# Graph network kernel: two of the eight window loads of a source block are begun by ACT instead of SP

## The chip, the cores and the metric

One core of one Trainium2 chip runs the whole program. The metric is the time of one execution on the device in microseconds (us); less is better. Engines are called as the profile calls them: PE (matmul) and PEld (its weight load), DVE (vector), ACT (scalar), POOL (GpSimd) and SP, which only begins DMAs. A q behind the name (SPq, ACTq) marks work of that engine's instruction queue: loads of registers and the beginning of DMAs.

## The reference

Two graph layers over 100,000 nodes with 64 features and 50,000 edges.

```python
h = jnp.maximum(_layernorm(x, axis=-1), 0.0)
x = x + _L0_gnn_ref(h, edge_index, edge_attr_32, u, batch0, W1, b1, W2, b2)
#   seg_sum, seg_max of the edges' attributes by source node, seg_mean = seg_sum / max(cnt, 1)
#   h = relu(concat([seg_sum, seg_max, seg_mean, u[batch]]) @ W1 + b1);  return h @ W2 + b2
h = jnp.maximum(_layernorm(x, axis=-1), 0.0)
x = x + _L1_gnn_ref(h, W, b, src, dst)
#   agg = segment_sum(feat[src], dst);  return relu(agg @ W.T + b)
```

The first layer is keyed by the edges' source nodes, the second by their destination nodes.

## The kernel before

First the 50,000 edges are sorted by source node (DVE and PE, up to about 215 us). Then comes the **source stage**: 98 blocks of 512 sorted edges. For a block, POOL gathers the attributes (four indirect DMAs), ACT scales them (`scale_attr`), PE turns them (`turn_attr`), DVE scans them into running sums and maxima (`scans`), PE multiplies by W1 (`layer1`), ACT applies the ReLU (`hidden`), PE multiplies by W2 (`layer2`). The result is stored as a block of 512 records of 98 words in DRAM: ACT writes the upper part (`upper`) and the middle one (`middle`), DVE the rest (`remainder`, `lower`), and ACT begins the store (`store_rec`).

A second half of the same stage adds records to the dense table of nodes. A block of 1024 nodes needs the records of its nodes. They are not at a fixed place: eight **windows** of 112 records each are loaded, each from a row that stands in `start_row`. SP reads the eight rows into registers and begins eight DMAs (`windows`). DVE compares keys and makes one-hot matrices (`relative`, `onehots`), PE multiplies them with the windows (`expand`), DVE adds the node features `din` (`add_dense`), and SP stores `dout`. `din` and `dout` are moved for two blocks at a time, so SP begins one of each in every second block.

The **destination stage** has the same shape, with four loads of 2 x 112 records a block, and gathers of 64 features by POOL.

Each engine has one program in fixed order. The loops of all engines run over the same n, and each part is taken some steps late: the record store of block n - 2 (`SRC_REC`), windows of block n - 5 (`SRC_WIN`), the one-hots of n - 7 (`SRC_HOT`), `expand` of n - 8 and `add_dense` of n - 9. `windows(0, m)` waits until the record block m + 2 (`AHEAD`) has landed in DRAM (`rec_out`), and until `expand` of block m - 4 has freed the buffer (`expanded`, `WRING` = 4).

The loop of ACT, which the change touches:

```python
if valid(n - 1):
    hidden(n - 1)
if n % 2 == 0 and n >= 2 and valid(n + 2):
    load_rows((n + 2) // 2)
if valid(n + 2):
    scale_attr(n + 2)
if valid(n - SRC_REC):
    middle(0, n - SRC_REC)
if valid(n - 1):
    upper(n - 1)
if valid(n - SRC_REC):
    store_rec(0, n - SRC_REC)
```

Of the kernel before, what the change touches and what calls it, by code (L numbers as in the profile page):

```python
# [16 lines left out]
E = 50000  # L17
# [9 lines left out]
BLOCKS = -(-E // BLK)  # L27
# [3 lines left out]
PER = (8, 4)  # L31
WP = 112
WROWS = (WP, 2 * WP)
CONST = (125, 122)
AHEAD = 2
# [14 lines left out]

XRING = 8
HRING = 2
RRING = 4
WRING = 4
ORING = 3

SRC_REC, SRC_WIN, SRC_HOT, SRC_EXP, SRC_ADD, SRC_PUT = 2, 5, 7, 8, 9, 11
# [6 lines left out]
def valid(n):  # L64

    return 0 <= n < BLOCKS


def build(nc, x, src, dst, edge_attr, u, W1, b1, W2, b2, W, b, out):
# [3 lines left out]
    recs = [nc.dram_tensor(f"records{s}", [(BLOCKS + 1) * BLK, REC], F32).ap() for s in range(2)]  # L73

    with ExitStack() as ctx:
        def sb(name, shape, dt=F32):
            return ctx.enter_context(nc.sbuf_tensor(name, shape, dt))
# [4 lines left out]
        def sem(name):  # L82
            return ctx.enter_context(nc.semaphore(name))

        def several(name, k):
            return [sem(f"{name}_{b_}") for b_ in range(k)]
# [25 lines left out]
        limit = [sb(f"limit{s}", [1, GROUPS[s]]) for s in range(2)]  # L112
# [60 lines left out]
        start_row = [sb(f"start_row{s}", [1, GROUPS[s]], I32) for s in range(2)]  # L173
# [11 lines left out]
        hid = [sb(f"hid{b_}", [P, BLK]) for b_ in range(2)]  # L185
        rec = [sb(f"rec{b_}", [P, BT, REC]) for b_ in range(RRING)]
        win = [sb(f"win{b_}", [P, 8, REC]) for b_ in range(WRING)]
        rest = [sb(f"rest{b_}", [P, BT, D]) for b_ in range(2)]
        rel = [sb(f"rel{b_}", [P, 8, 2], BF16) for b_ in range(2)]
        oneh = [[sb(f"oneh{s}_{b_}", [P, 8, UNIT[s]], BF16) for b_ in range(HRING)] for s in range(2)]  # L190
        din = [sb(f"din{b_}", [P, 2, BLK]) for b_ in range(2)]
# [40 lines left out]
        s_tail = sem("tail_filled")  # L232
# [14 lines left out]
        s_preset = sem("windows_preset")  # L247
        s_start = sem("src_starts_ready")
# [5 lines left out]
        upper_ok, rest_ok, middle_ok, lower_ok = sem("upper_ok"), sem("rest_ok"), sem("middle_ok"), sem("lower_ok")  # L254
        rec_out = several("rec_out", RRING)
        win_in = several("win_in", WRING)
        rel_ok, hot_ok, expanded, added = sem("rel_ok"), sem("hot_ok"), sem("expanded"), sem("added")
# [39 lines left out]
        def delta(k):  # L297
            side, n = divmod(k, BLOCKS)
            return p_d[side][n % len(p_d[side])][:, 0:BT * D].rearrange("p (t d) -> p t d", d=D)
# [27 lines left out]
        def _(sp):  # L327
# [44 lines left out]
            def windows(side, m):  # L372

                g = BLOCKS * side + m
                starts = start_row[side][0:1, PER[side] * m:PER[side] * (m + 1)]
                _, at = nc.values_load_multi_w_load_instructions(starts, engines=[mybir.EngineType.SP], min_val=0, max_val=E,  # L376
                                                                 skip_runtime_bounds_check_because="each start is a count of rows, lowered to its limit on the chip")
                for n in range(AHEAD + 1) if m == 0 else [min(m + AHEAD, BLOCKS - 1)]:
                    stored = BLOCKS * side + n
                    sp.wait_ge(rec_out[stored % RRING], 16 * (stored // RRING + 1))  # L380
                if g >= WRING:
                    sp.wait_ge(expanded, g - WRING + 1)
                for q in range(PER[side]):
                    if side == 0:
                        sp.dma_start(win[g % WRING][0:WP, q, :], recs[side][bass.ds(at[q], WP), :]).then_inc(win_in[g % WRING], 16)  # L385
                    else:
                        sp.dma_start(win[g % WRING][0:WP, 2 * q:2 * q + 2, :],  # L387
                                     recs[side][bass.ds(at[q], 2 * WP), :].rearrange("(p a) r -> p a r", a=2)).then_inc(win_in[g % WRING], 16)
# [44 lines left out]
            with sp.Else():  # L433
# [28 lines left out]

                for slot in range(RRING):
                    sp.wait_ge(rec_out[slot], 16 * ((BLOCKS - 1 - slot) // RRING + 1))
                dense(0, x, T)
# [22 lines left out]
        def _(pool):  # L488
# [3 lines left out]
            def link(ins):  # L492
                step[0] += 1
                ins.then_inc(s_pool, 1)
                pool.wait_ge(s_pool, step[0])
# [46 lines left out]
            pool.wait_ge(s_wts, 1)  # L542
            for b_ in range(HRING):
                link(g.tensor_copy(oneh[0][b_][96:P, :, :], mask[0][96:P, 0:1].unsqueeze(2).to_broadcast([P - 96, 8, UNIT[0]])))
# [68 lines left out]
        def _(act):  # L613
            s = nc.scalar
# [22 lines left out]
            def scale_attr(n):  # L637
# [3 lines left out]
                                        scale=share[:, BT * n + t:BT * n + t + 1])  # L641
                last.then_inc(scaled, 1)

            def load_rows(k):

                act.wait_ge(feats_ok, 2 * k - 2)
                for r in range(3):
                    s.dma_start(c_rows[k % 2][FE * r:FE * (r + 1), :],
                                rows_src[r, 2 * BLK * k:2 * BLK * (k + 1)].partition_broadcast(FE)).then_inc(rows_in[k % 2], 16)
# [8 lines left out]
            def upper(k):  # L658
                act.wait_ge(m_ok, k + 1)
                if k >= RRING:  # L660
                    act.wait_ge(rec_out[k % RRING], 16 * (k // RRING))
                s.copy(rec_words[k % RRING][:, :, 0:D], delta(k)).then_inc(upper_ok, 1)
# [24 lines left out]
            from_columns(sx, p_t).then_inc(s_col, 1)  # L687
            act.wait_ge(s_col, 2)
            scale_attr(1)
            for n in range(BLOCKS + SRC_REC):  # L690
                if valid(n - 1):
                    hidden(n - 1)
                if n % 2 == 0 and n >= 2 and valid(n + 2):
# [4 lines that stand above are left out]
                    middle(0, n - SRC_REC)  # L698
                if valid(n - 1):
                    upper(n - 1)  # L700
                if valid(n - SRC_REC):
                    store_rec(0, n - SRC_REC)

# [46 lines left out]
        def _(dve):  # L750
# [362 lines left out]
            def onehots(side, m):  # L1113
                k = BLOCKS * side + m
                if m >= HRING:
                    dve.wait_ge(expanded, k - HRING + 1)
                dve.wait_ge(rel_ok, k + 1)
                half = UNIT[side] // 2
                v.tensor_tensor(oneh[side][m % HRING][0:WP, :, :].rearrange("p s (n i) -> p s n i", i=2),  # L1119
                                node_of[side][0:WP, :].rearrange("p (n i) -> p n i", i=2).unsqueeze(1).to_broadcast([WP, 8, half, 2]),  # L1120
# [162 lines left out]
        def _(pe):  # L1283
# [94 lines left out]
            def expand(side, m):  # L1378
# [6 lines left out]
                if side == 0:  # L1385
                    for s in range(8):
                        for w in range(3):
                            last = mm(to[:, D * s:D * (s + 1)], oneh[0][m % HRING][:, s, :], win_words[k % WRING][:, s, D * w:D * (w + 1)],  # L1388
                                      start=w == 0, stop=w == 2)
# [92 lines left out]
```

## Time and profile before

| | us |
|---|---|
| median of 3 runs | 1418.24 (1415.17 to 1421.8) |
| the profiled execution, its own time | 1411.54 |
| its span, first to last instruction | 1409.5 |
| mean granted clock of PE | 0.712 of full |
| busy: DVE 1027.4, PE 842.4, POOL 807.8, ACT 555.6 | of 1409.5 |
| bytes moved | 254.00 MB, 180 GB/s over the span |

The busy table counts calculation alone. SP has no row in it, because beginning a DMA is not counted as busy time; what SP does is seen in the chain and in its queue's rows. The source stage lies between about 240 and 842 us, the destination stage behind it.

### The profile page before, as it was taken

To read this page: it belongs to the slowest core of one execution; us is meant where nothing else is said; L and a number is where in the kernel's file an instruction comes from. 1 tells how busy PE (TensorE), PEld (TensorE's weight loads), DVE (VectorE), ACT (ScalarE), POOL (GpSimd) and SP (SyncE) were. 2 spreads that over 40 slices of the span, in tenths; PEclk is the share of its full clock that TensorE was granted. 3 is DMA by queue.
4 is the path that set the end of the run, shared out by engine and by line. 5 is a ranking of instruction groups with operands and counts; after the bars stand their busy time and mean duration, and the time that the engine had idled before them with its cause. 6 is when DMAs were issued, how large, how long until landed. Compare 5 with 4: busy or idle time off the path is not lost.

```text
span 1409.5 us, 30361 instructions
## 1 busy us (share of the span) xinstructions
PE 842.4 (60%) x9241; PEld 658.0 (47%) x9241; DVE 1027.4 (73%) x2673; ACT 555.6 (39%) x1711; POOL 807.8 (57%) x846
## 2 busy tenths in 40 slices
PE   0111017989888877788878722356655566665564
PEld 0010004566555555566555521256555465654564
DVE  9999898777777777777877632466776776767674
ACT  0200024544444444444444303544554554545540
POOL 6004027777776656656661007777777777777730
PEclk9975556766676678866777655577787877688787
DMA  1000002788888788888887761478878878887788
GB/s 49 0 0 0 0 20 76 175 225 215 228 218 224 216 217 227 227 228 218 238 204 217 206 191 32 122 208 237 233 224 241 236 216 251 228 254 220 216 238 233
DMA packets 342230, 254.00 MB, mean 180 GB/s; under 512 B 129144, under 2 KB 305116, under 8 KB 342066
## 3 DMA queue, kind: packets, MB, share of 16 engines
q1 hardware_dynamic: 281986, 174.88, 45.2%
q10 hardware_dynamic: 34992, 57.84, 12.4%
q0 software_dynamic: 25088, 19.32, 7.3%
q8 instruction: 75, 1.23, 0.4%
q14 instruction: 89, 0.73, 0.2%
HBM read 159.45 MB, written 92.43 MB: 179 GB/s over the span
## 4 chain that ended last, share of the span: by engine, by line
SPq 30%; POOL 24%; issue 17%; DVE 17%; PE 5%; DMA 5%; ACT 2%; ACTq 0%; POOLq 0%; DVEq 0%
POOL xa L569 24%; SPq L385 22%; SPq L376 4%; DMA xa<-node_table,gi 3%; DVE ka L940 2%; DVE kb L940 2%; SPq L398 2%; DVE ka L941 2%; SPq L402 2%; DVE kb L941 2%; SPq L387 1%; PE p_z L1367 1%; PE p_m L1375 1%; DMA records<-rec 1%; ACT hn L714 1%
## 5 line engine op out<-in xcount | busy, mean ns | idle before, releaser
L569 POOL DMA_INDIRECT xa<-node_table,gi x392 | 391.8, 1000 | 215.5 <-issue 117.3
L557 POOL DMA_INDIRECT xa<-in_edge_attr_dram,gi x392 | 380.4, 970 | 227.3 <-issue 111.1
L1119 DVE TENSOR_TENSOR oneh<-node_of,rel 112x1024 bf16<-112x1024 bf16 (+1 forms) x196 | 186.7, 953 | 1.1
L1169 DVE BATCH_NORM_STATS2 stat<-xa 128x6 f32<-128x64 f32 x392 | 58.9, 213 | 171.4 <-DMA xa<-node_table,gi 171.4
L1367 PE MATMUL p_z<-feats,w_s 96*128 96x512 f32 x196 | 158.3, 902 | 5.0 <-DVE feats L1088 4.5
L714 ACT ACTIVATE hn<-xa,nmr,rstd 128x64 f32<-128x64 f32 x392 | 140.6, 429 | 45.9 <-ACT rec L668 42.8
L1375 PE MATMUL p_m<-w_s,hid 128*128 128x64 f32 x784 | 149.0, 352 | 0.0
L1375 PEld LDWEIGHTS p_m<-w_s,hid 128*128 128x128 f32 x784 | 133.1, 256 | 16.6 <-issue 10.6
L667 ACT COPY rec<-rn 128x4 f32<-128x4 f32 x196 | 39.5, 202 | 250.8 <-DVE rest L1095 245.3
L655 ACT ACTIVATE hid<-p_z,bias_z 128x512 f32<-128x512 f32 x98 | 113.3, 1156 | 55.7 <-PE p_z L1367 43.7
L1133 DVE TENSOR_TENSOR dout<-p_t,din 128x512 f32<-128x512 f32 x49 | 33.9, 692 | 133.2 <-issue 110.1
L1086 DVE TENSOR_TENSOR_SCAN feats<-c_rows,feats,p_g 64x512 f32<-64x512 f32 x97 | 122.7, 1265 | 4.1 <-PE p_g L1360 4.1
L706 ACT ACTIVATE sd<-mv,eps_t 128x4 f32<-128x4 f32 x98 | 29.1, 297 | 243.8 <-DVE mv L1174 232.4
L1088 DVE TENSOR_TENSOR_SCAN feats<-c_rows,feats,p_g 32x512 f32<-32x512 f32 x97 | 123.2, 1271 | 1.4
L1388 PE MATMUL p_t<-win,oneh 128*128 128x64 bf16 x1176 | 59.1, 220 | 95.7 <-DVE oneh L1119 88.0
L1395 PE MATMUL p_t<-win,oneh 128*128 128x64 bf16 x1584 | 73.1, 219 | 68.9 <-DVE oneh L1119 68.8
L1395 PE MATMUL p_z<-win,oneh 128*128 128x64 bf16 x1536 | 70.3, 218 | 70.7 <-DVE oneh L1119 70.7
L1395 PE MATMUL p_u<-win,oneh 128*128 128x64 bf16 x1584 | 71.0, 216 | 59.1 <-DVE oneh L1119 58.7
L1388 PEld LDWEIGHTS p_t<-win,oneh 128*128 128x128 bf16 x1176 | 53.3, 116 | 110.0 <-DVE oneh L1119 100.7
L1395 PEld LDWEIGHTS p_t<-win,oneh 128*128 128x128 bf16 x1584 | 69.2, 116 | 75.8 <-DVE oneh L1119 75.2
L1360 PEld LDWEIGHTS p_g<-ident,xa 128*64 128x64 f32 x392 | 58.2, 149 | 95.2 <-issue 87.1
L1395 PEld LDWEIGHTS p_z<-win,oneh 128*128 128x128 bf16 x1536 | 66.3, 115 | 77.5 <-DVE oneh L1119 77.2
(261 smaller groups left out, 1588.9 us busy)
## 6 DMA issues: line engine op xcount, KB each, us to landing
records<-rec ACTq DMA_DIRECT2D x196, 196.0 KB
win<-records SPq DMA_DIRECT2D x784, 42.9 KB
win<-records SPq DMA_DIRECT2D x392, 85.8 KB
node_table<-dout SPq DMA_DIRECT2D x49, 512.0 KB, 6.1
din<-node_table SPq DMA_DIRECT2D x49, 512.0 KB
out_dram<-dout SPq DMA_DIRECT2D x49, 512.0 KB
din<-in_x_dram SPq DMA_DIRECT2D x48, 512.0 KB, 5.1
c_rows<-rows_src ACTq DMA_DIRECT2D x141, 128.0 KB
```

Of the source, the lines that this page charges most:

```text
L385: sp.dma_start(win[g % WRING][0:WP, q, :], recs[side][bass.ds(at[q], WP), :]).then_inc(win_in[g % WRING], 16)
L557: g.indirect_dma_start(out=xa[n % XRING][:, t, 0:FE], out_offset=None, in_=edge_attr, in_offset=bass.IndirectOffsetOnAxis(ap=gi[0][:, BT * ...
L569: g.indirect_dma_start(out=xa[k % XRING][:, t, :], out_offset=None, in_=T, in_offset=bass.IndirectOffsetOnAxis(ap=gi[1][:, BT * n + t:BT * ...
L655: s.activation(hid[n % 2][:, :].rearrange("p (t n) -> p n t", n=P), p_z[n % 2][:, :].rearrange("p (n t) -> p n t", t=BT), ACT.Relu, bias=b ...
L714: last = s.activation(hn[n % 2][:, t, :], xa[k % XRING][:, t, :], ACT.Relu, bias=nmr[n % 2][:, t:t + 1], scale=rstd[n % 2][:, t:t + 1])
L1086: v.tensor_tensor_scan(f[0:64, :], c[0:64, at:at + BLK], p_g[n % 2][0:64, :], first[0:64], ALU.mult, ALU.add)
L1088: v.tensor_tensor_scan(f[64:96, :], c[64:96, at:at + BLK], p_g[n % 2][0:32, :], first[64:96], ALU.min, ALU.max).then_inc(feats_ok, 1)
L1119: v.tensor_tensor(oneh[side][m % HRING][0:WP, :, :].rearrange("p s (n i) -> p s n i", i=2), node_of[side][0:WP, :].rearrange("p (n i) -> p ...
L1367: mm(p_z[n % 2][:, :], w1_s[:, :], feats[n % 2][:, :], start=True, stop=True).then_inc(z_ok, 1)
L1375: last = mm(p_m[n % 2][:, D * t:D * (t + 1)], hid[n % 2][:, P * t:P * (t + 1)], w2_s[:, :], start=False, stop=t == BT - 1)
L1388: last = mm(to[:, D * s:D * (s + 1)], oneh[0][m % HRING][:, s, :], win_words[k % WRING][:, s, D * w:D * (w + 1)], start=w == 0, stop=w == 2)
L1395: last = mm(to[:, (2 * q + t) * D:(2 * q + t + 1) * D], oneh[1][m % HRING][:, 2 * q + a, P * t:P * (t + 1)], win_words[k % WRING][:, 2 * q ...
```

## The change

The last two of the eight windows of a source block are begun by ACT, on ACT's DMA queue. SP reads six start rows into its registers and begins six DMAs; ACT reads two start rows and begins two DMAs with the same waits, between `upper` and `store_rec` of its loop. ACT's loop of the source stage is three steps longer, so that the last windows have a place. Nothing changes in the bytes that are moved, nor in the destination stage.

```diff
+BY_ACT = 2
             def windows(side, m):
 
                 g = BLOCKS * side + m
-                starts = start_row[side][0:1, PER[side] * m:PER[side] * (m + 1)]
+                begun = PER[side] - (BY_ACT if side == 0 else 0)
+                starts = start_row[side][0:1, PER[side] * m:PER[side] * m + begun]
...
-                for q in range(PER[side]):
+                for q in range(begun):
...
+            def last_windows(m):
+
+                at_row = PER[0] * m + PER[0] - BY_ACT
+                starts = start_row[0][0:1, at_row:at_row + BY_ACT]
+                _, at = nc.values_load_multi_w_load_instructions(starts, engines=[mybir.EngineType.Activation], min_val=0, max_val=E,
+                                                                 skip_runtime_bounds_check_because="each start is a count of rows, lowered to its limit on the chip")
+                for n in range(AHEAD + 1) if m == 0 else [min(m + AHEAD, BLOCKS - 1)]:
+                    act.wait_ge(rec_out[n % RRING], 16 * (n // RRING + 1))
+                if m >= WRING:
+                    act.wait_ge(expanded, m - WRING + 1)
+                for q in range(BY_ACT):
+                    s.dma_start(win[m % WRING][0:WP, PER[0] - BY_ACT + q, :], recs[0][bass.ds(at[q], WP), :]).then_inc(win_in[m % WRING], 16)
...
-            for n in range(BLOCKS + SRC_REC):
+            for n in range(BLOCKS + SRC_WIN):
+                if n == SRC_WIN:
+                    act.wait_ge(s_preset, WRING)
+                    act.wait_ge(s_tail, 64)
+                    act.wait_ge(s_start, 1)
...
                 if valid(n - 1):
                     upper(n - 1)
+                if valid(n - SRC_WIN):
+                    last_windows(n - SRC_WIN)
                 if valid(n - SRC_REC):
                     store_rec(0, n - SRC_REC)
```

ACT's program in the middle of the source stage, before: one odd step of the loop, from `middle` to the next `hidden`. An ISA row, where there is one, is the arithmetic on a register that makes an address.

```order
L667 COPY rec<-rn 128x4 [waits rest_ok]
L668 COPY rec<-rest 128x4x64
L662 CAST rec<-p_m 128x4x64 [waits rec_out_0,m_ok]
L674 DMA records<-rec 128x392 [waits lower_ok,middle_ok]
L655 ACTIVATE hid<-p_z,bias_z 128x128x4 [waits m_ok,z_ok]
```

The same place of ACT's program in the changed kernel, whose line numbers differ (L682 is `middle`, L677 `upper`, L650 and L657 the new function, L689 `store_rec`, L670 `hidden`):

```order
L682 COPY rec<-rn 128x4 [waits rest_ok]
L683 COPY rec<-rest 128x4x64
L677 CAST rec<-p_m 128x4x64 [waits rec_out_1,m_ok]
L650 TENSOR_LOAD start_row
L657 ISA [waits expanded,rec_out_3]
L657 DMA win<-records 112x98
L657 ISA
L657 DMA win<-records 112x98
L689 DMA records<-rec 128x392 [waits lower_ok,middle_ok]
L670 ACTIVATE hid<-p_z,bias_z 128x128x4 [waits m_ok,z_ok]
```

Five instructions and one new wait, for the record block stored one step earlier, now stand ahead of the record store and of the next `hidden`. SP's program in the changed kernel, one block of the source stage with the beginning of `din` (L400) and the store of `dout` (L404) behind it:

```order
L378 TENSOR_LOAD start_row
L387 ISA [waits expanded,rec_out_2]
L387 DMA win<-records 112x98
L387 ISA
L387 DMA win<-records 112x98
...
L400 DMA din<-in_x_dram 128x2x512 [waits added]
L404 DMA node_table<-dout 128x2x512 [waits added]
```

In the rows left out stand four more pairs of ISA and DMA, where the kernel before has six.

## Rows read from the trace of the kernel before

**Rows 1.** The page, the chain that ended last: shares of the span by engine
```profile
SPq 30%; POOL 24%; issue 17%; DVE 17%; PE 5%; DMA 5%; ACT 2%; ACTq 0%; POOLq 0%; DVEq 0%
```

**Rows 2.** The same chain between 287.46 and 830.72 us, shares by line
```profile
by line: SPq L385 54.8%; issue 19.9%; SPq L376 10.3%; SPq L398 3.7%; SPq L402 3.5%; DMA records<-rec 1.1%; PE p_z L1367 1.0%; PE p_m L1375 0.9%; DVE feats L1088 0.7%; PE p_t L1388 0.7%; DVE feats L1086 0.6%; PE p_u L1388 0.6%; DVE oneh L111
```

**Rows 3.** Waits of SP's queue, 287.46 to 830.72 us: total, times, longest
```profile
SPq L398 <- DVE dout L1133: 0.5, 1, 0.5
```

**Rows 4.** SP's timeline: start us, us, what; first, middle and last pairs of blocks
```profile
287.46 0.46 SPq L402 DMA_DIRECT2D node_table<-dout  x1
...
592.74 0.46 SPq L402 DMA_DIRECT2D node_table<-dout  x1
594.00 11.15 SPq L385 DMA_DIRECT2D win<-records  x16
605.20 0.47 SPq L398 DMA_DIRECT2D din<-in_x_dram  x1
605.72 0.46 SPq L402 DMA_DIRECT2D node_table<-dout  x1
...
830.72 0.47 SPq L402 DMA_DIRECT2D node_table<-dout  x1
```

**Rows 5.** The chain's pieces from 596 us: start us, us, what
```profile
596.37 0.32 SPq L385
...
596.87 0.32 SPq L385
```

**Rows 6.** SP's load of start rows, source stage, then destination stage: ns min/median/max
```profile
L376 SPq TENSOR_LOAD <-start_row x90: 520/529/2502, 288.0 to 824.2; - x90
...
L376 SPq TENSOR_LOAD <-start_row x77: 297/303/731, 950.3 to 1349.1; - x77
```

**Rows 7.** DVE's timeline: three starts of the table addition, one wait
```profile
597.92 0.69 DVE L1133 TENSOR_TENSOR dout<-p_t,din 128x512 f32<-128x512 f32 x1 [3.39 <-issue]
...
602.66 0.69 DVE L1133 TENSOR_TENSOR dout<-p_u,din 128x512 f32<-128x512 f32 x1
...
610.05 0.69 DVE L1133 TENSOR_TENSOR dout<-p_t,din 128x512 f32<-128x512 f32 x1 [2.76 <-issue]
```

**Rows 8.** The page, DMA issues: KB each, median us from issue to landing
```profile
din<-in_x_dram SPq DMA_DIRECT2D x48, 512.0 KB, 5.1
```

**Rows 9.** Waits, 287 to 831 us: total, times, longest
```profile
ACT rec L667 <- DVE rest L1095: 223.5, 85, 5.7
DVE dout L1133 <- issue: 110.1, 40, 6.2
```

**Rows 10.** ACT's read of one value into a register, behind the source stage
```profile
L725 ACTq TENSOR_LOAD <-fast x1: 483/483/483, 813.7 to 813.7; - x1
```

**Rows 11.** ACT's timeline around one block
```profile
604.21 0.36 ACT L662 CAST rec<-p_m 128x256 bf16<-128x256 f32 x1
604.33 0.36 ACTq L674 DMA_DIRECT2D records<-rec  x1
605.73 1.16 ACT L655 ACTIVATE hid<-p_z,bias_z 128x512 f32<-128x512 f32 x1 [1.16 <-PE p_z L1367]
```

**Rows 12.** The chain, 243 to 249 us: one turn of hidden, layer2, layer1
```profile
243.38 1.15 ACT hid L655
...
244.97 1.90 PE p_m L1375 x8
246.87 1.83 PE p_z L1367 x2
248.70 0.02 issue
248.72 1.15 ACT hid L655
```

**Rows 13.** Timeline of PE: two starts of expand
```profile
600.21 1.45 PE L1388 MATMUL p_t<-win,oneh 128*128 128x64 bf16 x24 [3.78 <-DVE oneh L1119]
...
606.34 1.22 PE L1388 MATMUL p_u<-win,oneh 128*128 128x64 bf16 x24
```

**Rows 14.** Timeline of POOL: one gather
```profile
609.31 0.94 POOL L557 DMA_INDIRECT xa<-in_edge_attr_dram,gi  x1 [0.30 <-issue]
```

**Rows 15.** Landings of 196 KB record stores: the page's quiet one, the chain's longest
```profile
records<-pad_rec SPq DMA_DIRECT2D x2, 196.0 KB, 2.4
...
532.82 5.87 DMA records<-rec
```

**Rows 16.** Stretches: us, then each engine's busy us (x), PE clock, DMA share, GB/s
```profile
287.46:830.72 543.26, 435.59 (x3468) 308.74 (x3467) 401.12 (x617) 237.50 (x682) 313.24 (x324) 0.70 0.82 219
...
249.18:287.46 38.28, 32.71 (x236) 22.76 (x235) 29.11 (x42) 20.68 (x61) 28.91 (x31) 0.72 0.74 179
...
350.00:400.00 50.00, 44.01 (x315) 31.48 (x314) 36.70 (x56) 22.08 (x64) 38.12 (x40) 0.61 0.87 226
396.00:402.00 6.00, 6.00 (x46) 3.80 (x45) 3.31 (x4) 2.46 (x8) 4.48 (x6) 0.76 1.00 271
```

## The prediction

> **What bounds the kernel now.** I began with the chain that ended last, because the busiest engines need not be the ones that are waited for. The largest share of it, 30%, is SP's queue, which does no calculation at all [rows 1]. So I asked for the chain in the source stage alone, 287.46 to 830.72 us: the window loads' line (L385) has 54.8% of it, the reading of start rows (L376) 10.3%, `din` and `dout` 7.2%, and 19.9% is the short gaps between such instructions [rows 2]. Together that is 92% of the stage. The list of SP's waits over the same 543 us holds half a microsecond [rows 3]: SP begins DMAs without a pause, and everybody else is paced by it.
>
> The pace: from the `dout` store at 287.46 to that at 830.72 there are 44 pairs of blocks, so 543.26 / 44 = 12.35 us for a pair, 6.17 for a block [rows 4]. How others feel it is seen in DVE: its table addition starts at 597.92, 602.66 and 610.05, so one block takes 4.74 us and the next 7.39, of which 2.76 are a wait without a named releaser [rows 7]. SP began `din` at 605.20 [rows 4] and such a load lands 5.1 us later [rows 8], which is just when DVE goes on. That wait is 110.1 us in 40 blocks, and ACT's wait for DVE (223.5 us) follows from it [rows 9].
>
> **What the change takes from SP.** Undisturbed loads follow each other every 0.50 us (596.37, 596.87) [rows 5]; a pair of blocks loses four of them, 2.0 us. Many are stretched: L385 with all the gaps is (54.8% + 19.9%) of 12.35 = 9.2 us for 16, or 0.58 each, which would give 2.3 us. Reading eight start rows takes 0.53 us and four takes 0.30 [rows 6], 0.057 for a value, so six take 0.41, another 0.2 us in a pair. SP's pair becomes 12.35 - 2.2 = 10.1, or 9.8 with the stretched loads: 5.0 us for a block. The end of the stage may thus come at most 44 x 2.5 = 110 us earlier.
>
> **What it puts on ACT.** Two loads are 2 x 0.50 = 1.0 us by SP's row, since ACT's own cadence for such a load is not shown. Reading two start rows lies between 0.19 (0.30 less two values) and the 0.48 that ACT needed for one value elsewhere [rows 6, 10]; I take 0.3, nearer the same instruction on SP. So ACT's queue is held 1.3 us (1.2 to 1.5) a block between `upper` and the store of the records. In the block shown, the store begins at 604.33 and `hid` at 605.73, after 1.16 us of waiting for PE [rows 11]: the store would begin near 605.6 and `hid` near 606.0, 0.3 late. In the blocks in which ACT waits 2 to 5 us for DVE it costs nothing. If that cover is gone, the next one late is PE's `layer2` and then DVE's scan.
>
> **The new wait.** ACT now waits until the record block stored one step earlier has landed. The old program never waited for it there. From one record store to the next this makes a ring: landing, two loads and their registers 1.1 us, the store's own turn 0.4. A landing takes 2.4 us in quiet and 5.87 at the longest that the chain shows [rows 15]; the ring is 3.9 to 7.4 us. Ordinary stores should lie in the middle, and I take 4.0, so 5.5 us a block. The other new wait, for `expand` of block m - 4, is free: PE runs it before the `layer2` whose result `upper` has already waited for. SP's own wait for the records has no entry in its list of waits [rows 3], and a store 1.3 us late is still repaid by two loads less ahead of `din`.
>
> **Who is next.** For a block: DVE 4.74 without a wait [rows 7]; POOL four gathers of 0.94 + 0.30, 4.96 [rows 14]; SP 5.0. PE depends on its clock, 0.70 of full on average, that is 2.4 GHz for four tenths of the time and 1.2 GHz for six [rows 16]. At 1.2 GHz the turn `hid`, `layer2`, `layer1` takes 5.34 us (243.38 to 248.72) [rows 12], and with `expand` in it a whole block of PE takes 6.13 (600.21 to 606.34) [rows 13]. PE can lag in such stretches, and catch up when the clock is high. The DMA engines: share 0.82 at 12.35 us is 10.1 us of work in a pair; the fullest 50 us shown have 0.87, a burst of 6 us has 1.00 [rows 16]. At 0.87 a pair cannot be under 11.6, at 1.00 not under 10.1.
>
> At this point the Trainium skill speaks against the change. Its page "DMA: Bandwidth & Descriptors", section "Issuing engines are not separate DMA queues", says that DMAs begun by several engines run on the same 16 engines, and that a second one saves only the time to initiate, which is usually small beside the DMA itself. Taken alone it would leave the time at 1411.5; the rows put that initiating time at 92% of this stage.
>
> **The sum.** No single limit stands out: 10.0 (POOL, SP), 10.7 (PE's turn at low clock), 11.0 (ACT's record ring), 10.1 to 11.6 (DMA) for a pair. Several limits that alternate cost more than the mean one, so I take 11.2 us, which makes the DMA share 0.90. The gain is (12.35 - 11.2) x 44 = 51 us. Before 287 us SP is only starting and after 831 only the last windows are left; both count as nothing. The destination stage is the same program and just starts earlier. From the profiled execution's 1411.5 this gives 1361; that execution was 6.7 us under the median of 1418.2, so on the median's scale I forecast **1368**.
>
> **The rivals.**
> - *Full gain.* PE stays at its high clock more, DMAs pack, and POOL and SP set the pace at 10.1 to 10.7 a pair. The calculating engines have the room: DVE is busy 401 of 543 us, POOL 313 [rows 16]. Against it: PE at low clock cannot. Gain 73 to 99 us, about 1332.
> - *ACT takes SP's place in part.* Landings of 4.5 us on average, as the records now follow two loads on the same queue, make the ring 6.0 and the pair 11.7 to 12.2. Gain 7 to 29 us, about 1400. For it: 5.87 us is seen already with the old queue.
> - *Slower: the ring of the records passes SP's old pace.* It decides from landings of 6.17 - 1.5 = 4.7 us on average. At 5.0 a block takes 6.5, 0.33 x 98 = 32 us more, about 1450; at 4.8, 1428. Against it: SP waits for the records of two steps ahead in the same way and hardly notices today [rows 3].
> - *The change does not bring what it says.* SP has fewer loads but each is stretched more, since the DMA engines are full; the pace stays, 1412 to 1424. For it: loads of SP already cost 0.58 instead of 0.50. Against it: the share was 0.82, not 0.95.
>
> **How the numbers follow.** Forecast (pair 10.8 to 11.6, gain 33 to 68, 1350 to 1385) 0.50; full gain 0.16; partial 0.17; no change 0.08; slower 0.09. About 0.5% (7 us) is what a measurement of this kernel can tell from no change. Faster by more than that: 0.50 + 0.16 + 0.17 = 0.83, less 0.01 for the thin end of the partial case: 0.82. Within 0.5%: 0.09. Slower: 0.09. The range cuts the bottom half of the full gain and everything from no change up: 1336 to 1408 holds 0.5 + 0.1 + 0.16, rounded by the tails between the cases to 0.8.
>
> **What would show it.** Right: a pair of blocks between two `dout` stores is 10.8 to 11.6 us; SP now has waits, of several tenths of a microsecond a block, and its share of the chain in the stage falls well below 92%; DVE's wait ahead of the table addition falls from 2.8 us; ACT's wait for DVE shrinks and a record wait appears on ACT's first load; DMA share near 0.9; the destination stage keeps its length. Wrong: if the pair stays above 12 us, look whether ACT's first load waits most of the time (ring of the records) or SP's loads average well over 0.6 us (DMA full). If the pair is under 10.5, PE's clock will be clearly over 0.70.

## The result, and the profile after

The change makes the kernel 1.2% slower: 1434.48 us (median of 10 runs, 1427.32 to 1443.05) against 1417.70 (10 runs, 1407.27 to 1426.91), ratio 1.0123 with a 95% interval of 1.009 to 1.0156. The forecast was 1368, range 1336 to 1408. The outcome is on the side of the rival *slower*, which had 0.09.

The chain of the source stage is another one now (292 to 844 us, shares by line; L657 is ACT's window loads, L650 its read of start rows, L663 the scan rows, L689 the record store):

```profile
by line: DMA records<-rec 29.0%; issue 22.8%; ACTq L657 13.2%; PE p_m L1396 9.4%; ACT hid L670 5.7%; ACTq L650 5.6%; ACTq L663 3.1%; ACTq L689 2.8%; ACT xa L642 2.7%; PE p_z L1388 2.3%; PE p_m L1394 1.9%; ACT rec L677 1.6%; PE p_t L1409 1.6
```

SP, 92% of this chain before together with the gaps [rows 2], is gone from the part of it shown. The landing of ACT's own record store leads, and ACT's queue follows. SP now waits, where it had half a microsecond of waits in the whole stage [rows 3] (total us, times, longest):

```profile
SPq L387 <- DMA records<-rec: 106.7, 44, 4.0
```

So the change did what it says: SP is relieved, and has time to spare. The waits of the others, 292 to 844 us:

```profile
ACT hid L670 <- issue: 140.2, 49, 3.9
PEld p_m L1394 <- ACT hid L670: 122.2, 77, 3.5
...
ACT rec L682 <- DVE rest L1116: 25.8, 31, 2.8
```

ACT's wait for DVE, 223.5 us before [rows 9], has shrunk to 25.8. What stands ahead of `hid` now is mostly "issue" (140.2 us), which is time in which ACT's own queue was at work, and PE waits 122.2 us for `hid`. So ACT waits far less for the others than before, and they wait for ACT. The loss is to be seen in the stage's length (line: ns min/median/max, first and last start):

```profile
L404 SPq DMA_DIRECT2D node_table<-dout x49: 372/460/1473, 292.2 to 864.1; - x49
```
```profile
L571 POOL DMA_INDIRECT xa<-node_table,gi x392: 940/944/2007, 867.7 to 1373.3; - x196
```

Before, the first table store began at 287.5 and the last at 841.3, and POOL's first gather of the destination stage at 844.8; now these are 292.2, 864.1 and 867.7. The stage ends 22.8 us later. The destination stage is 4.7 us shorter than it was (1409.5 - 844.8 = 564.7, 1427.7 - 867.7 = 560.0), and the span 18.2 us longer.

Two other causes can be set aside. The stretch of the source stage (us, busy us of each engine, then PE's granted clock, the DMA share and GB/s) reads:

```profile
292.00:844.00 552.00, 433.78 (x3427) 315.39 (x3426) 397.92 (x613) 235.04 (x685) 312.39 (x322) 0.69 0.78 213
```

PE's granted clock was 0.69 of full here and 0.70 before, and the DMA engines were less full than before, 0.78 against 0.82 [rows 16].

Here a mistake of mine in counting comes to light. From 287.46 to 830.72 us lie 45 pairs of blocks, not 44: 49 stores, the last three begun behind 830.72. The pair took 12.07 us before, not 12.35. In the changed kernel, 292.23 to 853.47 us, it takes 12.47. 45 x 0.40 = 18 us, and 4.8 us come from the later start.

Two steps of ACT's loop, from the chain (start us, us, what):

```profile
590.03 5.05 DMA records<-rec
...
595.23 0.39 ACTq L657
...
595.77 1.16 ACTq L657
...
597.03 0.41 ACTq L689
...
600.38 0.27 ACTq L650
...
600.88 0.33 ACTq L657
...
601.37 1.10 ACTq L657
...
602.56 4.86 DMA records<-rec
```

The store begun at 590.03 lands 5.05 us later, and only then may ACT begin its windows. The second of them takes 1.16 us, and the next store begins at 597.03, after 7.00 us. The landing of that one is short and hidden; the following store begins at 602.56, 5.53 us later. 7.00 + 5.53 = 12.53 us, the pair of blocks. The step that ends with the store at 597.03 is called the odd one below, and the one that ends at 602.56 the even one, by the numbers of the blocks stored. In the same stretch ACT's own timeline:

```profile
594.05 0.37 ACT L677 CAST rec<-p_m 128x256 bf16<-128x256 f32 x1 [0.37 <-PE p_m L1396]
595.23 1.70 ACTq L657 DMA_DIRECT2D win<-records  x2
597.03 0.41 ACTq L689 DMA_DIRECT2D records<-rec  x1
597.55 1.15 ACT L670 ACTIVATE hid<-p_z,bias_z 128x512 f32<-128x512 f32 x1 [3.12 <-issue]
...
600.28 0.36 ACT L677 CAST rec<-p_m 128x256 bf16<-128x256 f32 x1
600.88 1.59 ACTq L657 DMA_DIRECT2D win<-records  x2
602.56 0.53 ACTq L689 DMA_DIRECT2D records<-rec  x1
603.19 1.13 ACT L670 ACTIVATE hid<-p_z,bias_z 128x512 f32<-128x512 f32 x1 [2.55 <-issue]
```

From `upper` (L677) to the store 2.98 and 2.28 us pass, and to the next `hid` 3.50 and 2.91, where the kernel before had 0.12 to the store [rows 11]. Over 72 blocks from the middle of the stage I worked out, from the starts of these instructions in the trace, the mean way from `upper` to the store: 2.69 us in the even steps and 2.47 in the odd ones. In the even steps the register read takes 1.20 and there is no wait behind it; in the odd ones the read takes 0.50, and a wait for the landing 0.8. The landings of the record stores, worked out from the semaphore events of the DMAs, are 4.97 us for the even blocks and 2.53 for the odd ones (3.40 and 2.55 before).

The two steps shown above are not average ones. Over those 72 blocks the odd step takes 6.25 us: 5.0 for the landing of the store before it, and 1.24 from there to its own store; ACT waits for the landing in 30 of the 36. The even step takes 6.40, although ACT waits for no landing there: it is ACT's own row of work, with the slow read in it (0.55 in the step shown, 1.20 on average). Half a pair of the kernel before is 6.04, so both steps are too long, each for a reason of its own. (These 72 blocks are a little slower than the whole stage, 12.65 us a pair against 12.47.)

### The profile page after: what moved, and what is told of

Same layout as the page of the kernel before. It is cut to its first block, busy times and chain, and to the rows that moved or that the text cites. A ratio compares the mean times of both kernels' runs of the same rounds, so it can differ in the third digit from the quotient of the medians.

```text
span 1427.7 us, 30557 instructions
## 1 busy us (share of the span) xinstructions
PE 842.2 (59%) x9241; PEld 663.7 (46%) x9241; DVE 1026.6 (72%) x2673; ACT 553.6 (39%) x1711; POOL 805.7 (56%) x846
## 4 chain that ended last, share of the span: by engine, by line
POOL 25%; issue 18%; DVE 15%; DMA 14%; ACTq 10%; PE 10%; ACT 6%; SPq 2%; POOLq 0%; DVEq 0%
POOL xa L571 25%; DMA records<-rec 12%; ACTq L657 5%; PE p_m L1396 4%; ACT hid L670 3%; ACTq L650 2%; DVE ka L961 2%; DVE kb L961 2%; DVE ka L962 2%; PE p_z L1388 2%; DVE kb L962 1%; DMA xa<-node_table,gi 1%; SPq L389 1%; ACTq L689 1%; ACTq L663 1%
## 5 line engine op out<-in xcount | busy, mean ns | idle before, releaser
L571 POOL DMA_INDIRECT xa<-node_table,gi x392 | 387.3, 988 | 210.8 <-issue 209.5
L670 ACT ACTIVATE hid<-p_z,bias_z 128x512 f32<-128x512 f32 x98 | 112.0, 1143 | 256.8 <-issue 142.9
L1388 PE MATMUL p_z<-feats,w_s 96*128 96x512 f32 x196 | 164.4, 934 | 4.5 <-DVE feats L1109 4.5
L1396 PEld LDWEIGHTS p_m<-w_s,hid 128*128 128x128 f32 x784 | 133.8, 257 | 16.5 <-issue 10.4
L1416 PE MATMUL p_t<-win,oneh 128*128 128x64 bf16 x1584 | 72.2, 218 | 64.5 <-DVE oneh L1140 64.3
L1394 PE MATMUL p_m<-nc,one_b 3*128 3x256 bf16 x98 | 32.4, 330 | 119.0 <-ACT hid L670 117.4
L1416 PEld LDWEIGHTS p_u<-win,oneh 128*128 128x128 bf16 x1584 | 66.8, 113 | 75.5 <-DVE oneh L1140 75.2
L1416 PEld LDWEIGHTS p_t<-win,oneh 128*128 128x128 bf16 x1584 | 68.4, 115 | 70.9 <-DVE oneh L1140 70.5
L642 ACT ACTIVATE xa<-xa,share 128x32 f32<-128x32 f32 x392 | 91.7, 306 | 14.8 <-issue 14.5
```

The lines of the kernel that those rows point to most:

```text
L571: g.indirect_dma_start(out=xa[k % XRING][:, t, :], out_offset=None, in_=T, in_offset=bass.IndirectOffsetOnAxis(ap=gi[1][:, BT * n + t:BT * ...
L642: last = s.activation(xa[n % XRING][:, t, FE:2 * FE], xa[n % XRING][:, t, 0:FE], ACT.Copy, scale=share[:, BT * n + t:BT * n + t + 1])
L670: s.activation(hid[n % 2][:, :].rearrange("p (t n) -> p n t", n=P), p_z[n % 2][:, :].rearrange("p (n t) -> p n t", t=BT), ACT.Relu, bias=b ...
L1388: mm(p_z[n % 2][:, :], w1_s[:, :], feats[n % 2][:, :], start=True, stop=True).then_inc(z_ok, 1)
L1396: last = mm(p_m[n % 2][:, D * t:D * (t + 1)], hid[n % 2][:, P * t:P * (t + 1)], w2_s[:, :], start=False, stop=t == BT - 1)
L1416: last = mm(to[:, (2 * q + t) * D:(2 * q + t + 1) * D], oneh[1][m % HRING][:, 2 * q + a, P * t:P * (t + 1)], win_words[k % WRING][:, 2 * q ...
```

## The experiments

Two theories were written down at first. **A**: the ring sets the pace: store, landing, ACT's wait, two loads, store. **B**: ACT's row of work is simply too long, mostly by reading registers and beginning DMAs, whatever it waits for. A third came from the traces, and is told below. All ratios are to the kernel before, on the same chip, with 95% intervals; where two changed kernels are compared, it is by these ratios.

**Relief of SP alone.** In `windows(0, m)` of the kernel before:

```diff
-                starts = start_row[side][0:1, PER[side] * m:PER[side] * (m + 1)]
+                begun = 6 if side == 0 and m >= WRING else PER[side]
+                starts = start_row[side][0:1, PER[side] * m:PER[side] * m + begun]
...
-                for q in range(PER[side]):
+                for q in range(begun):
```

> The kernel before, in which SP begins only six of the eight window loads of a source block from block 4 on, and nobody begins the other two (the last two windows keep the records of the first blocks, so the table sums are not those of the reference, and 86 KB a block are not moved). It asks what SP's relief alone is worth. If SP's issuing is what paces the kernel before, as I forecast, the pair of blocks falls from 12.35 us to 10.4 to 11.2 and the run takes 0.94 to 0.965 of the kernel before. If something else would stop it at once (PE at its low clock, DMA), the pair stays over 12 and the ratio is 0.99 to 1.00.

Measured: 0.9616 (0.9587 to 0.9645), 1363.4 us. The table stores begin from 284.2 to 791.0 us, and between the first and the 46th of them a pair takes 11.02 us:

```profile
L403 SPq DMA_DIRECT2D node_table<-dout x49: 372/473/1962, 284.2 to 791.0; - x49
```

That is inside the 10.4 to 11.2 expected. 86 KB a block less are moved here, which may flatter the 3.8%. But the best version, further below, moves every byte and begins as few loads on SP, and still gains 3.0%. Nor is it the clock: the four runs took 1363.1 to 1365.8 us at mean granted clocks from 0.739 to 0.800. So SP's queue did set the pace of the kernel before, and without it the pair takes some 11 us. Half of my forecast was sound: what was wrong lies on ACT.

**The wait alone.** In ACT's loop of the kernel before, between `upper` and `store_rec`:

```diff
+                if valid(n - SRC_WIN):
+                    wait_landed(n - SRC_WIN)    # the two waits of last_windows, no load
```

> The kernel before, with only the new waits of the change put into ACT's loop at the same place (record block m + 2 landed, expand of block m - 4 done); SP begins all eight loads, ACT none. Theory A (the ring of the record stores: ACT may not go on before its last store has landed) taken alone makes this as slow as the change, 1.01. Theory B (what holds ACT is its own register load and the two loads beginning, 2.6 us instead of 1.3 between upper and store) says that the wait costs nothing by itself, since a landing is shorter than a block's time: 0.998 to 1.004.

Measured: 1.0037 (1.0013 to 1.0061), at the upper end of what theory B allows. As long as ACT is early, waiting costs little, 0.4%.

**The windows one step later.** In ACT's loop of the changed kernel, which gets one step more:

```diff
-            for n in range(BLOCKS + SRC_WIN):
+            for n in range(BLOCKS + SRC_WIN + 1):
...
-                if valid(n - SRC_WIN):
-                    last_windows(n - SRC_WIN)
+                if valid(n - SRC_WIN - 1):
+                    last_windows(n - SRC_WIN - 1)
```

> The changed kernel with ACT's two window loads taken one step of the loop later (block n - 6 instead of n - 5), so that the records they wait for were stored two steps ago and have landed; everything else is the same, ACT's issuing too. Theory A: the ring is gone and the pair falls to about 11, 0.955 to 0.97 of the kernel before. Theory B: ACT's 2.6 us stay, only its mean wait of about 0.5 us a block goes, so 1.01 less 3 per cent at most: 0.98 to 1.00.

Measured: 1.0314 (1.0279 to 1.0349). Both theories missed. The wait for the records is gone, but another has come (290 to 860 us):

```profile
DVE rel L1127 <- DMA win<-records: 94.1, 48, 3.1
```

ACT begins the two windows at the end of its step m + 6, and DVE wants them in the middle of m + 7. In the chain, such a load begins at 598.30 us and DVE goes on at 603.04. The kernel before had 11.8 us of this wait. I had looked only at what ACT waits for, not at who waits for the windows. As a test of A against B the run says nothing.

**The store first.** In the changed kernel:

```diff
-                if valid(n - SRC_WIN):
-                    last_windows(n - SRC_WIN)
                 if valid(n - SRC_REC):
                     store_rec(0, n - SRC_REC)
+                if valid(n - SRC_WIN):
+                    last_windows(n - SRC_WIN)
```

> The changed kernel with store_rec ahead of last_windows in ACT's loop: the record store is no longer held by the register load, the wait and the two loads, and the record that is waited for was stored a whole step earlier. The work on ACT between one hidden and the next is the same. Theory A: as in the run one step later, 0.955 to 0.97. Theory B: 0.98 to 1.00, since hidden is still held by the same 2 us.

Measured: 0.9868 (0.9833 to 0.9903), within theory B's figures and 2.5% under the change. The same instructions in another order turn the loss into a gain. `hid` is still held, and ACT's register read has become conspicuous: median 0.54 us, at most 2.51.

```profile
L650 ACTq TENSOR_LOAD <-start_row x98: 487/535/2506, 252.6 to 801.4; - x98
```

**The price of the wait.** A pair of runs, in which ACT's windows come from the other record tensor, which nobody writes in this stage, so that the wait can be left out without a race. Both have:

```diff
-                    s.dma_start(win[m % WRING][0:WP, PER[0] - BY_ACT + q, :], recs[0][bass.ds(at[q], WP), :]).then_inc(win_in[m % WRING], 16)
+                    s.dma_start(win[m % WRING][0:WP, PER[0] - BY_ACT + q, :], recs[1][bass.ds(at[q], WP), :]).then_inc(win_in[m % WRING], 16)
```

and the second also:

```diff
-                for n in range(AHEAD + 1) if m == 0 else [min(m + AHEAD, BLOCKS - 1)]:
-                    act.wait_ge(rec_out[n % RRING], 16 * (n // RRING + 1))
```

> The reference for the next run. The changed kernel, with ACT's two windows loaded from the other record tensor (filled with -1 during the sort, 98 stores in SP's idle time there), at the same rows, with all the waits of the change. The last two windows thus hold no records and the sums are not those of the reference. Both theories: as the change, 1.01, with 0.005 either way for the fill.

Measured: 1.012 (1.0076 to 1.0163), 1439.0 us, as the change.

> The same kernel as the run before without ACT's wait for the landed records, which the other tensor does not need; the same sums are left out. Theory A (the ring store, landing, two loads, store sets the pace): the pair of blocks falls to about 11 and the ratio is 0.96 of the kernel before. Theory B (ACT's own row of work is too long: 2.6 us between upper and store, of which the wait is 0.4 on average by the profile): 0.98 to 0.99, that is 0.4 us x 98 = 38 us under the run before at most.

Measured: 0.9921 (0.9891 to 0.9951), 1410.2 us. The wait is worth 29 us in the changed kernel, less than the 38 that theory B allowed at most (its 0.98 to 0.99 is just missed) and well short of what A said (0.96). It is more than the whole loss of 17 us; yet without it the gain is 0.8%, where SP's relief alone gave 3.8%. So neither is the whole cause.

**The reading of the rows.** Four runs move or shape the register read. First, it goes behind `scale_attr`, where ACT used to be idle, and the store comes first:

```diff
                     scale_attr(n + 2)
+                if valid(n - SRC_WIN):
+                    at = last_rows(n - SRC_WIN)     # the two start rows into registers
...
                     store_rec(0, n - SRC_REC)
+                if valid(n - SRC_WIN):
+                    last_windows(n - SRC_WIN, at)   # the waits and the two loads
```

> The changed kernel with ACT's parts in another order: the two start rows are read behind scale_attr, where ACT used to wait for DVE, the records are stored right behind upper, and the two loads begin behind the store. Against the run with the store first alone (0.987) only the register load moves: 0.5 us in one step and 1.4 in the other. Theory B: up to 0.95 us x 98 = 93 us less, since something else will set the pace first (DVE, POOL): 0.95 to 0.97. Theory A: nothing, 0.987, as this does not touch the ring.

Measured: 0.9732 (0.9689 to 0.9775). Against the store first alone (0.9868) the read's place is worth 1.4%, just short of the 0.95 to 0.97 of theory B. Theory A had nothing for it.

The same read moved early, with the loads left ahead of the store:

```diff
                     scale_attr(n + 2)
+                if valid(n - SRC_WIN):
+                    at = last_rows(n - SRC_WIN)
...
                 if valid(n - SRC_WIN):
-                    last_windows(n - SRC_WIN)
+                    last_windows(n - SRC_WIN, at)
```

> The changed kernel with the two start rows read behind scale_attr, and nothing else moved: ACT's wait for the landed records and its two loads still stand ahead of the record store. Theory A (the ring of the landing sets the pace): no change, 1.01. Theory B (ACT's row of work): the read's 0.5 and 1.2 us leave the way from upper to store, but in the step in which it waited for a landing anyway the wait grows by as much; half of it comes through, 0.985 to 1.00.

Measured: 1.0021 (0.9981 to 1.0061), 1.0% under the change and a little over the 0.985 to 1.00 of theory B: the landing that ACT then waits for eats up part of it, as expected. In the same 72 blocks the even step went from 6.40 to 5.43 us, and the odd one from 6.25 to 6.86: the store of the even block now follows `din` after 3.3 us instead of 4.4, lands in 5.6 instead of 5.0, and ACT waits for it.

**One window by ACT instead of two**:

```diff
-BY_ACT = 2
+BY_ACT = 1
```

> The changed kernel with one window by ACT and seven by SP. ACT's held time shrinks by one load (0.55 us), SP's grows by as much, to about 5.6 us a block. Theory B: 0.985 to 1.00, better than the change by about half a microsecond a block. Theory A: the landing sets the pace and one load less helps the ring by 0.55 us in every second block, 1.00.

Measured: 1.021 (1.0163 to 1.0256): slower than with two, outside both. The chain of this run has SP's read of start rows at 23.2%, and just behind the store of `dout` it takes 3.00 us:

```profile
404.71 0.61 SPq L400
...
405.38 0.46 SPq L404
405.84 0.04 issue
405.88 3.00 SPq L378
```

Between 290 and 830 us, the 42 such reads that begin within 1 us of the start of the `dout` store take 2.47 us on average, and the other 44 take 1.04.

That gave **theory C**. The shortest reads of the traces are not in the order of their number of values. The rows are, in this order, of one value and of seven (one window by ACT), of two and of six (the changed kernel):

```profile
L650 ACTq TENSOR_LOAD <-start_row x84: 283/288/867, 293.6 to 816.2; - x84
```
```profile
L378 SPq TENSOR_LOAD <-start_row x84: 914/1290/3244, 292.2 to 817.6; - x84
```
```profile
L650 ACTq TENSOR_LOAD <-start_row x88: 492/504/2214, 293.1 to 838.3; - x88
```
```profile
L378 SPq TENSOR_LOAD <-start_row x88: 714/888/1997, 292.7 to 837.6; - x88
```

With four at 297 and eight at 520 [rows 6] this reads as one piece for every whole four and one for every value left over, 0.2 us each and 0.1 besides: one 1 piece, two 2, four 1, six 3, seven 4, eight 2. The six values that SP reads after the change cost it more than the eight before.

> The changed kernel, but the start rows are read into registers in whole fours: SP reads all eight and uses six, ACT reads four and uses the last two. The traces so far have the shortest register read of 1, 2, 4, 6, 7 and 8 values at 0.28, 0.49, 0.30, 0.71, 0.91 and 0.52 us. Theory C (a read costs by its pieces: each whole four and each value left over takes 0.2 us, and more where DMAs are begun): ACT's read falls from 0.50 to 0.30 in one step and from 1.2 to 0.5 or so in the other, SP's from 0.71 to 0.52; ACT's row of work is 0.2 to 0.4 us a block shorter, 20 to 40 us: 0.985 to 1.00. If the number of values doesn't matter: 1.012.

```diff
-                starts = start_row[side][0:1, PER[side] * m:PER[side] * m + begun]
+                starts = start_row[side][0:1, PER[side] * m:PER[side] * (m + 1)]
...
-                at_row = PER[0] * m + PER[0] - BY_ACT
+                at_row = PER[0] * m + PER[0] - 4       # and reads four
...
```

Measured: 1.0068 (1.0035 to 1.0101), 0.5% under the change, less than the 1.2% at least that I had expected. The intervals overlap (1.009 to 1.0156 for the change), so the gain itself is not shown. The reads themselves did as theory C says, ACT's and then SP's:

```profile
L650 ACTq TENSOR_LOAD <-start_row x91: 308/317/1653, 292.5 to 839.1; - x91
```
```profile
L378 SPq TENSOR_LOAD <-start_row x90: 520/528/1376, 290.3 to 840.0; - x90
```

ACT's went from 0.50 to 0.32 at the median. Much of it is eaten up by the landing in the step in which ACT waits anyway: by the starts in the trace, the even step went from 6.40 to 5.99 us, while the wait in the odd one grew by 0.2 us and the step from 6.25 to 6.46.

The run with one window has the same two edits put on `BY_ACT = 1`:

> The run with one window by ACT (1.021), with SP reading eight start rows and ACT four, nothing else changed. SP's read of seven took 2.5 us in one step and 1.0 in the other. Theory C: with 0.5 to 0.6 us SP's pair of blocks loses 2 us or more and something else sets the pace: 0.97 to 0.99. If ACT's place in the loop was the cause: 1.01 to 1.02.

Measured: 0.9863 (0.9817 to 0.9909). Nothing but the shape of the two reads was changed against the run with one window (1.021), and ACT's read got no shorter (0.32 us against 0.29), so SP's read of seven values was its cause: 3.4% of the run. The pair of blocks went from 12.59 to 11.89 us.

**Whose bytes make the landing long.** In SP's loop of the changed kernel:

```diff
-                if (n - SRC_HOT) % 2 == 0 and valid(n - SRC_HOT):
-                    load_dense(0, (n - SRC_HOT) // 2, x)
-                if (n - SRC_PUT) % 2 == 0 and valid(n - SRC_PUT):
-                    store_dense(0, (n - SRC_PUT) // 2, T)
+                if (n + 1 - SRC_HOT) % 2 == 0 and valid(n + 1 - SRC_HOT):
+                    load_dense(0, (n + 1 - SRC_HOT) // 2, x)
+                if (n - 1 - SRC_PUT) % 2 == 0 and valid(n - 1 - SRC_PUT):
+                    store_dense(0, (n - 1 - SRC_PUT) // 2, T)
```

> The changed kernel with SP's load of din moved one step earlier and its store of dout one step later, so that both stand in the other step of the pair; the scan rows on ACT's queue stay where they are. If SP's megabyte makes the record store's landing long, the long landings (5.0 us against 2.5) move to the other blocks; if the scan rows on ACT's own queue do, they stay. In the first case the step with ACT's slow register read is no longer the one with the short landing, so the two delays may fall into one step and the time stays within 1 per cent of the change, 1.00 to 1.02.

Measured: 0.9946 (0.9918 to 0.9974), faster than I had said. Why it is faster was not taken apart; a new wait even came with it (290 to 831 us), where the changed kernel had 0.7:

```profile
DVE rel L1127 <- DMA win<-records: 83.2, 55, 3.7
```

By the semaphore events the long landings moved to the other blocks: 2.8 us in the even ones and 3.9 in the odd, where it was 5.0 and 2.5. ACT's slow register read moved as well, to the odd step. So it is chiefly the megabyte of SP, `din` and `dout`, that makes both long. The scan rows on ACT's own queue, alone in their step now, leave a landing at 2.8, near the 2.5 of an undisturbed one; with both in one step it was longer than with either. The run with SP's relief alone agrees: there ACT begins no window, and its even stores land in 4.9 us, with `din` begun 1.0 us ahead of them on average. In the kernel before, SP was so late that `din` began 0.4 us behind that store on average, and it landed in 3.4; where `din` came about 1 us ahead it was 5.2 (5 stores), where it came about 1 us behind, 2.7 (14 stores).

**The versions that beat both kernels.** The order of the run with the rows early, and the reads in whole fours, that is both diffs together:

> The order of the run with the rows read early (0.973), and the reads in whole fours. Theory C: SP's iteration is 0.2 us and more shorter, ACT's read was partly hidden already: 0.96 to 0.97. If reading is hidden in that order: 0.973.

Measured: 0.9701 (0.9638 to 0.9764), 1377.8 us: 3.0% faster than before and 4.2% than the change (0.9701 / 1.0123). The pair takes 11.33 us. Against the rows early alone (0.9732) the two intervals overlap, so the fours are not shown to help in this order. A long landing costs little in this order: with `din` begun 1.8 us ahead of them, the even stores land in 6.1 us here, where it was 5.0 in the changed kernel. The same with `BY_ACT = 1`:

> The same kernel with one window by ACT and seven by SP, whose read is of eight values here instead of seven. The run with one window was 2.1 per cent slower than the kernel before, and its chain has SP's register read at 23 per cent. Theory C: with that read short, SP takes 7 loads and 0.53 us, about 5.6 us a block: 0.975 to 0.99, faster than before. If it was the window count that made it slow, it stays over 1.0.

Measured: 0.9769 (0.9706 to 0.9831), as expected for theory C; two windows by ACT are not shown to be better than one in this order, since the intervals overlap.

## Why the prediction was wrong, point by point

- **What bounds the kernel now**: right. SP's queue had 92% of the stage, and taking loads from it, with nothing put elsewhere, gave 0.9616. The number of pairs was miscounted (44 for 45), so the pair was 12.07 us and not 12.35; with it, a pair of 11.2 would have given 39 us of gain instead of 51. That does not change the sign. "Both count as nothing", of the time before 287 us and behind 831, was wrong for the first: 4.8 us of the loss are there.
- **What the change takes from SP**: right in the loads, wrong in the read. I had six values at 0.41 us, between four and eight; they took 0.71 at least and 0.89 at the median. For a pair that is 0.39 us more at the least (2 x 0.714 against 2 x 0.520), where I had 0.2 less. It did not decide here, since SP had 106.7 us of waits left.
- **What it puts on ACT**: the step that failed. "So ACT's queue is held 1.3 us (1.2 to 1.5) a block between `upper` and the store of the records": it was 2.69 and 2.47 us in the two steps. The read was 1.20 and 0.50 instead of 0.3, the rest of the row up to the store 1.5 and 1.3, where I had 1.0, and in the odd step the wait came on top, 0.8. I had priced each at its undisturbed row, although SP's own reads were stretched up to 2.5 us in the same traces [rows 6], and I did not ask in which step that falls. The 0.48 us of rows 10 for one value was no good guide either: the same engine reads one value in 0.28 in this stage.
- **The new wait**: "a landing of 4.0, so 5.5 us a block" took a mean where the two steps differ: 5.0 and 2.5. The mean landing, 3.75, is below the 4.7 from which I said the ring would decide (4.5 with the right pair). It decided anyway, because only one step needs to be late: the landing of 5.0 and 1.24 behind it make the 6.25 there, and the other step cannot give it back, since ACT's own row takes 6.40 (5.5 where the read is undisturbed). The ring and ACT's row were in my sum two limits side by side (11.0 and less); on one in-order queue they follow each other. The rival *slower* had the right ring, but by a mean landing of 4.8 to 5.0 that was not reached, so its nearness to the measured time is partly luck. (Its own sum for 4.8 gives 1430, not 1428.)
- **"The other new wait ... is free"**: nothing in the traces speaks against it. (There are two new waits in ACT's program, this one and that for the records, where "The change" speaks of one.) "SP's own wait for the records": it came, 106.7 us, but SP had the time.
- **"What would show it"**: three of the signs of a right forecast came, SP's waits (106.7 us, 1.1 a block), its leaving the chain, and ACT's shorter wait for DVE. They say that SP is relieved, and nothing of the time. The pair (12.47 for 10.8 to 11.6) and the DMA share (0.78 for 0.9) were the signs that told.
- **The trap in "who is next"**: a faster SP begins its megabyte earlier, 4.4 us ahead of the record store that ACT now waits for, where `din` came 0.4 us behind it before. My rival named the two loads on ACT's queue as the reason for longer landings; the run with `din` and `dout` in the other step shows that it was chiefly SP's transfers.
- **The Trainium skill's rule** ("DMA: Bandwidth & Descriptors", "Issuing engines are not separate DMA queues"): that a second issuing engine saves only the time to initiate agrees with these runs, but here that time was worth 3.0% (the best version, the same bytes). The time is small for one load, 0.50 us; sixteen of them in a row on one queue, with the reads, made up nearly all of SP's pair of 12.07 us. That DMAs of all issuing engines share the 16 engines agrees too: with `din` and `dout` on SP's queue ahead of it, a store on ACT's takes 5.0 us to land instead of 2.5.

What stays open: the full 17 us are not divided among causes by adding single effects, as the parts replace each other. The wait is worth 29 us, the place of the store 2.5%, the place of the read 1.0 to 1.4%, each with the rest left as it was; its shape alone, 0.5%, is not clear of the noise with two windows by ACT. Why a register read is slower just behind the beginning of large transfers was not tried by itself; that it moves with them is shown.

## What to carry to other kernels

An engine that looks 60% idle can still have no slack: what is moved into its in-order program lands between a wait and the next thing that others need. Put the part that others wait for (here the store) first, reads of registers where the engine waits anyway, and waits last; that order alone was worth 4% here. When a queue is relieved, ask what it will now begin earlier, and beside which transfer; and price a ring in each of its steps, not at the mean.

## What the runs showed of the hardware that I had not expected

- A read of values from on-chip memory into an engine's registers takes, at the least, 0.28 us for one value, 0.49 for two, 0.30 for four, 0.71 for six, 0.91 for seven and 0.52 for eight. Reading more than is needed, in whole fours, is shorter: 0.52 against 0.91 for SP's seven, which took 3.4% off a run, and 0.32 against 0.50 at the median for ACT's two.
- The same read is stretched behind the beginning of a megabyte of transfers on SP's queue, on ACT too: up to 3.24 us for SP's seven values and up to 2.21 for ACT's two in the changed kernel, where the 44 reads of ACT between 290 and 830 us that begin 5 us or more behind the `dout` store take 0.49 to 0.52. When the megabyte moves to the other step, ACT's slow reads move with it.
- A record store of 196 KB lands in 2.5 us, in 5.0 with a megabyte begun on another queue 4.4 us ahead of it (and 384 KB of scan rows on its own), and in 6.1 with the megabyte 1.8 us ahead. That moves when the megabyte moves.
